# Decay exponents of four sub-blocks as 32-row tiles of TensorE, in two blocks a chunk

**Trace summary.** The page is one execution under the profiler, slowest core; times in us unless marked ns, Lnnn a source line. Parts: engine busy times, 40 slices in busy tenths (PEclk is TensorE's granted clock), DMA queues, the critical chain, the costliest instruction groups (busy, mean ns, idle before and its releaser), DMA issues.

```text
span 2660.4 us, 52451 instructions; the slowest of 8 cores (2631.8 to 2660.4 us)
## 1 busy us (share of the span) xinstructions
PE 2530.2 (95%) x15336; PEld 1263.2 (47%) x15336; DVE 1915.0 (72%) x3427; ACT 1383.6 (52%) x2686; POOL 537.9 (20%) x1109
## 2 busy tenths in 40 slices
PE   4999999999999999999999999999888999999999
PEld 2445454544545454554545454454443444444444
DVE  4666867786777878787787878777667666676664
ACT  3574656565665656565565656556533233232330
POOL 1122222322322222232222232222210000000000
PEclk9999999999999999999999999999988999999999
DMA  8967656656657656655655565555766765766644
GB/s 144 207 138 157 120 143 147 147 148 147 153 138 170 147 133 148 161 150 124 162 135 138 143 162 121 155 144 146 201 177 201 195 218 183 224 190 198 222 126 127
DMA packets 431237, 425.15 MB, mean 160 GB/s; under 512 B 328304, under 2 KB 361200, under 8 KB 421232
## 3 DMA queue, kind: packets, MB, share of 16 engines
q1 hardware_dynamic: 395680, 251.89, 38.3%
q0 software_dynamic: 35280, 169.92, 24.4%
HBM read 222.54 MB, written 159.38 MB: 144 GB/s over the span
## 4 chain that ended last, share of the span: by engine, by line
PE 70%; DVE 11%; DMA 8%; issue 5%; ACT 4%; DVEq 0%; POOL 0%; SPq 0%; ACTq 0%; POOLq 0%
PE pb L814 19%; PE pb L873 15%; PE pb L859 15%; PE pb L842 13%; DVE acc L1277 7%; DMA xtm<-sp_xc 3%; DMA wr<-sp_wbc 2%; ACT acc L1044 2%; PE pb L943 2%; PE pb L947 2%; PE pb L827 1%; PE pb L904 1%; DVE ybs L1394 1%; DMA uF<-ut 1%; PE pb L962 1%
## 5 line engine op out<-in xcount | busy, mean ns | idle before, releaser
L1277 DVE SCALAR_TENSOR_TENSOR acc<-xp,kfc,acc 128x512 f32<-128x512 bf16 x768 | 571.5, 751 | 129.6 <-ACT acc L1044 66.8
L814 PE MATMUL pb<-uF,wx 128*128 128x512 bf16 x2048 | 476.5, 381 | 11.7 <-ACT acc L1044 6.4
L814 PE MATMUL pb<-uF,wz 128*128 128x512 bf16 x2048 | 485.0, 380 | 1.0 <-ACT zst L1064 1.0
L842 PE MATMUL pb<-xc,wr 128*128 128x512 bf16 x2048 | 457.8, 382 | 18.6 <-DMA wr<-sp_wbc 18.4
L859 PE MATMUL pb<-wf,xtm 128*128 128x512 bf16 x1536 | 353.6, 380 | 0.0
L814 PEld LDWEIGHTS pb<-uF,wx 128*128 128x128 bf16 x2048 | 199.8, 98 | 259.8 <-issue 24.9
L842 PEld LDWEIGHTS pb<-xc,wr 128*128 128x128 bf16 x2048 | 199.3, 99 | 253.0 <-issue 28.9
L814 PEld LDWEIGHTS pb<-uF,wz 128*128 128x128 bf16 x2048 | 193.8, 98 | 222.1 <-issue 13.5
L873 PE MATMUL pb<-wz,wx 128*128 128x512 bf16 x1024 | 228.0, 384 | 1.8 <-DVE wx L1466 1.8
L873 PE MATMUL pb<-wz,xc 128*128 128x512 bf16 x1024 | 223.8, 381 | 5.9 <-DVE xc L1466 5.9
L1040 ACT ACTIVATE xp<-pb 128x512 bf16<-128x512 f32 x256 | 152.2, 595 | 146.0 <-PE pb L814 141.1
(11 more groups left out here) (144 smaller groups left out, 3154.0 us busy)
## 6 DMA issues: line engine op xcount, KB each, us to landing
wr<-sp_wbc POOLq DMA_DIRECT2D x120, 512.0 KB, 5.2
sp_xc<-xc SPq DMA_DIRECT2D x64, 512.0 KB, 3.9
sp_y<-xc SPq DMA_DIRECT2D x64, 512.0 KB, 5.7
sp_z<-zst SPq DMA_DIRECT2D x120, 256.0 KB, 2.6
sp_x<-xb SPq DMA_DIRECT2D x16, 1024.0 KB, 8.0
wx<-sp_y POOLq DMA_DIRECT2D x8, 2048.0 KB, 8.1
wx<-sp_z POOLq DMA_DIRECT2D x8, 2048.0 KB, 9.5
xc<-sp_y POOLq DMA_DIRECT2D x8, 2048.0 KB, 8.1
```

The source lines that it names most:

```text
L814: mm = e.matmul(pb[:], w_[:, lo:lo + 128], uF[:, k * CH:(k + 1) * CH], start=(k == 0), stop=(k == KD - 1))
L842: mm = e.matmul(pb[:], wr[:, lo + k * 128:lo + (k + 1) * 128], xc[m % 2][:, k * CH:(k + 1) * CH], start=(k == 0), stop=(k == KI - 1))
L1277: e.scalar_tensor_tensor(out=acc[ot % 2][:], in0=xp[:, lo + k:lo + k + CH], scalar=cw[:, ot * 4 + k:ot * 4 + k + 1], in1=acc[ot % 2][:], o ...
```

**Old kernel.**

| | before |
|---|---|
| time, median of 3 runs | 2659.64 us (2658.26 to 2659.67) |
| the profiled execution: its time, its span | 2662.01 us, 2660.4 us |
| spans of the eight cores | 2631.8 to 2660.4 us |
| granted TensorE clock, medians of the two dies | 0.989, 0.989 |
| PE busy | 2530.2 us (95%), 15336 matmuls |
| DVE, ACT, POOL busy | 1915.0 (72%), 1383.6 (52%), 537.9 us (20%) |
| share of PE in the chain that ended last | 70% |
| matmuls of step `E` (line 904) | 512, 1.0% of that chain |

**Reference program.**

```python
x = x + 0.5 * ffn(layernorm(x), sign(weight))
x = x + attn(layernorm(x), ...)
x = x + 0.5 * ffn(layernorm(x), sign(weight))

# attn, a state-space scan with 8 heads of 256, state 64
x = silu(causal_conv(input @ Wx.T)); z = input @ Wz.T
b = x @ Wb.T; c = x @ Wc.T; dt = softplus(x @ Wdt.T + b_dt)
a = -exp(log_a)
def step(state, inp):
    x_t, b_t, c_t, dt_t = inp
    decay = exp(dt_t * a)
    state = decay * state + (dt_t * b_t) * x_t
    y_t = c_t . state
out = (group_norm(y + d_param * x) * silu(z)) @ Wout.T
```

**Modification.** The matmuls of step `E` take 32 rows of `s3` and of `sel` in place of 128, and four sub-blocks are issued one after another, each in its own rows and its own bank. A new step `EB` holds the 16 matmuls of one half `hb` for all four sub-blocks; there are two a chunk. `EB(m, 0)` stands behind `b(m, 1)`, `EB(m, 1)` behind the second `f`, in the last chunk behind `b(3)`. `E` stays in the list as the step of ScalarE (and of the engines that read `eb`), at the places given in the diff. `EB` waits for all four small banks before its first matmul.

```diff
@@ tail_steps
-    late = [[("E", m, k, 0), ("E", m, k, 1)] if not nxt else [] for k in range(NSUB)]
+    E = [[("E", m, su, hb) for su in range(NSUB)] for hb in range(2)]
...
-    out += [("b", m, 1)] + late[0] + gate[1]
+    out += [("b", m, 1), ("EB", m, 0)] + E[0][0:2] + gate[1]
...
-    out += [("b", m, 2)] + late[1] + sq[0:2] + gate[2]
+    out += [("b", m, 2)] + E[0][2:4] + sq[0:2] + gate[2]
...
-    out += [("b", m, 3)] + late[2] + sq[2:4] + gate[3]
+    out += [("b", m, 3)] + ([("EB", m, 1), E[1][0]] if not nxt else []) + sq[2:4] + gate[3]
...
     for k in range(8):
         if nxt:
-            out.append(("f", m + 1, k))
-            out.append(("E", m, k // 2, k % 2))
+            out += [("f", m + 1, k)] + ([("EB", m, 1)] if k == 1 else [])
+        if nxt and k in (1, 2, 3):
+            out.append(E[1][k - 1])
         if nxt and k % 2 == 1:
             out.append(("L2", m + 1, k // 2))
         if m == 0 and k == 5:
-            out += [("R2", 1, 0), ("N2", 1, 0), ("N2", 1, 1)]
+            out += [("R2", 1, 0), E[1][3], ("N2", 1, 0), ("N2", 1, 1)]
         elif nxt and k == 5:
-            out += [("R2", m + 1, 0), ("N2", m + 1, 0), ("T2", m + 1, 0),
+            out += [("R2", m + 1, 0), E[1][3], ("N2", m + 1, 0), ("T2", m + 1, 0),
                     ("N2", m + 1, 1), ("T2", m + 1, 1)]
...
-    out += [("c", m, 0)] + late[3] + gate[4] + sq[4:5]
+    out += [("c", m, 0)] + (E[1][1:3] if not nxt else []) + gate[4] + sq[4:5]
...
-    out += [("c", m, 1)] + gate[5] + sq[5:6]
+    out += [("c", m, 1)] + (E[1][3:] if not nxt else []) + gate[5] + sq[5:6]
@@
-SMALL = [s for s in STEPS if s[0] in ("P1", "P2", "Bt", "G", "D", "Y", "E", "ct", "gn")]
+SMALL = [t for s in STEPS if s[0] in ("P1", "P2", "Bt", "G", "D", "Y", "EB", "ct", "gn")
+         for t in ([("E", s[1], su, s[2]) for su in range(NSUB)] if s[0] == "EB" else [s])]
@@
-        def one_row(c):
-            return bass.AP(kb, KB_AT["sel"][0] + c, [[KB, 128], [0, 128]])
+        def one_row(su, h):
+            return bass.AP(kb, 32 * su * KB + KB_AT["sel"][0] + h, [[KB, 32], [0, 128]])
@@ pe_prog
-                elif kind == "E":
-                    _, m, su, hb = s
+                elif kind == "EB":
+                    _, m, hb = s
                     e.wait_ge(sem["s3"], m + 1)
-                    pb = smallbank(s)
+                    for su in range(NSUB):
+                        name, count = bank_free(SMALL[NSMALL[("E", m, su, hb)] - 4])
+                        e.wait_ge(sem[name], count)
                     for hq in range(4):
-                        h = hb * 4 + hq
-                        mm = e.matmul(pb[:, hq * 128:(hq + 1) * 128],
-                                      one_row(su * HEADS + h), s3[:],
-                                      start=True, stop=True)
-                    mm.then_inc(sem["pc"], 1)
+                        for su in range(NSUB):
+                            mm = e.matmul(
+                                smallbank(("E", m, su, hb))[:, hq * 128:(hq + 1) * 128],
+                                one_row(su, hb * 4 + hq), s3[32 * su:32 * su + 32, :],
+                                start=True, stop=True)
+                            if hq == 3:
+                                mm.then_inc(sem["pc"], 1)
```

More of the change, by code:

```diff
@@ L344 @@
                      ("trif", 128), ("rest", 2)))
-KB_AT, KB = _places((("ident", 128), ("sel", NSUB * HEADS)))
+KB_AT, KB = _places((("ident", 128), ("sel", HEADS)))
 def build_program():
@@ L794, in pe_prog @@
                         e.wait_ge(sem[name], count)
-                elif s in NSMALL:
+                elif s in NSMALL and kind != "E":
                     n = NSMALL[s]
@@ L1506, in _consts @@
     row = np.arange(128)
[L1507 to L1510, removed]
+    sel = np.zeros((128, HEADS), BF)
+    for h in range(HEADS):
+        sel[(row % 8 == h) & (row % 32 < 24), h] = 1.0
     rest = -np.stack([row % 32 >= 8, row % 32 >= 16], axis=1).astype(np.float32)
```

**Effect.** About level: a run takes 0.32% more time than it did.

The kernel became slower: the ratio of its time to the time before is 1.0032, 95% interval 1.0018 to 1.0046, which is 8.5 us on 2660 us. The median is 2668.65 us over nine executions.

What follows compares the result with a forecast made beforehand. TensorE was taken to bound the kernel where the change acts; 1.0 us won a chunk, 15 or 16 us over 16 chunks, less some returned as waits, net about 12 us: 2647 us, range 2639 to 2661.

Steps and rivals of the forecast that it cites:

- the new places should cost little: Both blocks of exponents at their new positions: no wait at the first, banks free at the second, 1 to 3 us lost at the end.
- some waits for loads: Over the kernel: some of the 15 or 16 us gain may return as waits for loads that don't get faster.
- That PE's time for the exponents is paid in full: Where the change acts, b, f and c follow without pause; eight `E` cost 1.8 us a chunk, 28 us over 16.
- The size of the block: Each block of 16 matmuls: 25 ns apiece, 0.40 us; two take 0.8 us a chunk in place of 1.8.
- That the split sums are ready before b(1) ends: At the first block: `s3` is written at 848.44, b(1) ends at 849.6, so the block need not wait.
- That the banks are free with 2 us to spare: At the second block: ScalarE needs 6.9 us for four `E` plus two evictions of b; the block stands about 10.4 us later.
- 1 to 3 us lost in the last chunk: Second block of the last chunk: only 6.9 us behind the first, gate's work on ScalarE between; 1 to 3 us lost once.
- The sum: Over 16 chunks: 1.0 us won in each, 15 or 16 us, some of it returned; net about 12 us.
- The rival in the forecast: Row tiles: each 32-row matmul still costs 55 ns, nothing won, waits for banks added, about 2666 us; no separate chance given.

**Why the prediction was wrong.**

The forecast was 2647 us, about 12 us faster; the kernel came out 0.32% slower, 2668.65 us. The step that failed was "the new places should cost little": they cost 17.1 us in three chunks, net of what the row tiles won there, where the forecast had 1 to 3 us in the last chunk and some waits for loads. The main cause of the outcome is the new place of the first block of exponents in chunk 0: it waits there 5.8 us for the split running sums, then four transposes wait 5.8 us in all for banks that the exponentials hold, and PE works 10.2 us of that stretch at half clock, where it was 3.4 us before. The step from chunk 0 to chunk 1 grew from 127.9 to 136.6 us, and with the two blocks of chunk 0 alone moved back, behind the last b and the fifth f, it took 126.6 to 126.9 us again. With chunk 0 alone arranged the new way in the kernel before, its matmuls left at 128 rows, the step took 138.3 to 139.1 us on the six cores that had no further stretch of low clock (127.9 before). Point by point:

- **That PE's time for the exponents is paid in full: right in the 13 ordinary steps.** With the row tiles undone and the places kept, the 13 ordinary steps took 1529.8 us, with them 1517.7 us: 0.93 us a step, which is two times the 0.47 us that a block differs by in the timeline.
- **The size of the block: near, and by luck, for the mechanism is another.** I forecast 0.40 us as 16 matmuls one after another at 25 ns, the distance of the dt matmuls. The block costs 0.43 us, but its matmuls go four at a time, every 56 ns, and about 0.2 us are lost at its two edges (last section).
- **That the split sums are ready before b(1) ends: wrong, in one chunk.** The rows I took it from were of a middle chunk, and there it holds in the new kernel too (no wait at either block). In chunk 0 DVE has the layer-norm statistics of four tiles and two normalisations ahead of the sums, and PE waited 4.7 to 5.8 us on the eight cores. I multiplied one chunk's timeline by 16 without looking at the order of the steps in chunk 0, though the diff's own branch for chunk 0 pointed at it.
- **That the banks are free with 2 us to spare: right in the ordinary chunks, wrong in chunks 0 and 9.** I looked at ScalarE's pace alone, and at the second block alone. (Its 1.7 us for one step of exponents adds two durations that overlap in the records; from 858.81 to 860.41 it is 1.6 us. That changes nothing here.) A bank in the ring can also belong to a step that stands only in some chunks: in chunk 9 that of the group-norm sums, which DVE reads behind a normalisation that waits for a DMA. There the first block waited 4.5 us; the step grew by 3.8 us and fell to 118.8 us (118.4 before) when chunk 9 was moved back as well, and the kernel with chunks 0 and 9 moved back was 0.8% faster than before (ratio 0.9888 to 0.9952).
- **1 to 3 us lost in the last chunk: too small, and at another place.** From chunk 15 to the end the kernel took 4.6 us more. The second block waits 1.2 us at most on any core; PE waits 6.6 us, where it had waited 2.0, at the products of b and c for ScalarE's copies of c, because the exponentials of three sub-blocks stood behind the first c where those of two had. With one of the three put ahead of it the wait was 2.8 us and the part from chunk 15 to the end 757.2 us (756.6 before).
- **The sum.** Over the chunks the gain was 11.1 us in 13 ordinary steps; 8.7, 3.8 and 4.6 us were given back, 17.1 in all, and 1.3 us came from a clock dip ahead of the change. With the three places mended the same row tiles gave 12.5 us in mean span, and a ratio of 0.9935 (0.9899 to 0.9972): about the net gain that I had forecast for the change as it was.
- **The rival in the forecast**, tiles that don't run side by side, did not happen. Nor do the row tiles themselves lower the clock: it was 0.9875 with all row tiles and the three places mended, 0.9877 before, 0.9851 after the change, and 0.9851 as well with the row tiles undone and the stalls kept (means over the executions). In the 13 ordinary steps it is 0.996 before and 0.997 after; the loss sits in the steps that stall.

**What to carry to other kernels.**

When steps of a common list are moved in every iteration, look at each kind of iteration, not at a middle one: the first, the last, and any with a step of its own. Gathering four banks' work into one block turns four late waits into one early wait for all of them, so ask for each bank who had it last, in the iteration where that owner is slowest. (How much of the wait in chunk 9 comes from the gathering and how much from the earlier place, no run here separates.) A gain of 0.9 us in each of 13 iterations is undone by three waits that a timeline of those three chunks would have shown.

**What the runs showed of the hardware.**

The starts of single matmuls (PE) and weight loads (PEld) in the first block of the ordinary chunk, ns from the span's start, core 1 of the kernel after:

```
PE    838895                                     last 128-row matmul of b(1)
PEld  839202 839205 839209 839212                32-row loads, four row groups
PE    839206 839210 839213 839216
PE    839273 839276 839279 839285
PE    839329 839332 839335 839340
PE    839385 839388 839390 839396
PEld  839539                                     first 128-row load of b(2)
PE    839543
```

Four 32-row matmuls start within 10 to 12 ns and the next four 56 to 67 ns later: side by side, at the price of one 128-row matmul of the same 128 columns (56 ns apart in the run with the row tiles undone). The Trainium skill, "TensorE: Matmul & The Clock Gate", Part 3, "The mechanism", has matmuls in different row groups start about 4 ns apart; this trace agrees, with 2 to 6 ns.

What I had not expected are the edges. The last full matmul of b(1) would make room at 839.11, 216 ns after its start, and the first tile starts at 839.206; the last four would be through at about 839.45, 56 ns after their start, and b(2) starts at 839.543. Some 0.09 us are lost on each side. It is not this block alone: over 248 blocks on the eight cores the median cost is 0.43 us, with the row tiles undone it is 0.89 us, which is 16 times 56 ns and leaves nothing for edges. There the load is hidden: with the row tiles undone the load at 842.609 starts 1 ns behind a matmul of b(1), and the next matmul follows at the normal distance of 0.215 us. At the edges of the tiles no load is recorded beside the matmuls of the other kind; the first load stands at the end of each gap, 4 ns ahead of the matmul. The gap is about as long as one load takes (91 to 100 ns), but whether it is the load that fills it, the records don't show.

On loads the Trainium skill, "TensorE: Matmul & The Clock Gate", Part 3, "The mechanism", says that they overlap running matmuls only where the row group differs, and also that a load into the background weight buffer is pulled ahead. The loads between full-row matmuls in this trace overlap with the same row group, which fits the second and not the first.

Two blocks of 16 are thus worth more than eight blocks of 4 would be: the two edges of a block together cost 0.18 to 0.2 us, as much as three or four 128-row matmuls of this size. That last comparison is an estimate from these figures and wasn't run.
